# Query and key rows fetched by four transfers a step in place of sixteen

**Profiler page.** The page is one execution under the profiler, slowest core; times in us unless marked ns, Lnnn a source line. Parts: engine busy times, 40 slices in busy tenths (PEclk is TensorE's granted clock), DMA queues, the critical chain, the costliest instruction groups (busy, mean ns, idle before and its releaser), DMA issues. The chain is left out here.

```text
span 1583.9 us, 27285 instructions
## 1 busy us (share of the span) xinstructions
PE 1244.9 (79%) x9888; PEld 549.7 (35%) x9888; DVE 609.1 (38%) x1580; ACT 1225.3 (77%) x1476; POOL 180.3 (11%) x176
## 2 busy tenths in 40 slices
PE   4555388888888888888888888888884937999997
PEld 2333132222222222232222222222223827888654
DVE  4766273322221211155332222112112679566376
ACT  1433399999999999999999999999992610788411
POOL 3112000000000000000000000000000000555475
PEclk9977599999999999999999999999996955899999
DMA  4454342222232330023142233023007320455544
GB/s 138 136 182 146 127 128 70 65 54 54 57 75 57 67 67 2 27 77 106 59 107 54 54 67 67 19 49 67 1 13 256 106 89 1 142 159 157 113 141 143
DMA packets 78743, 138.65 MB, mean 88 GB/s; under 512 B 19888, under 2 KB 43952, under 8 KB 76464
## 3 DMA queue, kind: packets, MB, share of 16 engines
q1 hardware_dynamic: 65168, 112.91, 24.9%
q0 software_dynamic: 8064, 23.08, 5.5%
q10 hardware_dynamic: 5408, 1.26, 0.4%
HBM read 97.35 MB, written 39.85 MB: 87 GB/s over the span
## 5 line engine op out<-in xcount | busy, mean ns | idle before, releaser
L522 ACT ACTIVATE a_probs<-psum 128x1024 f32<-128x1024 f32 x1088 | 999.2, 1130 | 2.6 <-PE psum L655 2.4
L680 PE MATMUL psum<-a_probs,V 128*32 128x512 f32 (+3 forms) x5120 | 582.0, 540 | 2.9 <-DVE a_probs L564 2.6
L564 DVE TENSOR_TENSOR a_probs<-a_probs,a_cap 128x256 f32<-128x256 f32 x512 | 198.9, 423 | 645.0 <-ACT a_probs L522 643.4
L655 PE MATMUL psum<-q_rows,k_rows 32*128 32x512 f32 (+3 forms) x2560 | 276.8, 447 | 179.7 <-ACT a_probs L522 163.4
L655 PEld LDWEIGHTS psum<-q_rows,k_rows 32*128 32x128 f32 x2560 | 116.7, 184 | 600.1 <-ACT a_probs L522 541.7
L680 PEld LDWEIGHTS psum<-a_probs,V 128*32 128x32 f32 x5120 | 111.8, 108 | 156.5 <-issue 136.3
L773 POOL DMA_DIRECT2D xn_rows<-f_xn x8 | 6.3, 784 | 1111.5 <-DVE f_xn L860 1111.5
L1216 ACT COPY work<-W 128x770 f32 x80 | 66.7, 834 | 81.7 <-DVEq L1244 62.8
L1299 PE MATMUL psum<-e_xsT,work 128*128 128x128 f32 x640 | 89.3, 284 | 0.2 <-issue 0.2
L1206 POOL DMA_INDIRECT work<-xn_rows,token x80 | 75.4, 942 | 119.2 <-POOLq L939 64.9
L1299 PEld LDWEIGHTS psum<-e_xsT,work 128*128 128x128 f32 x640 | 79.3, 195 | 4.5 <-issue 1.8
(11 more groups left out here) (144 smaller groups left out, 977.5 us busy)
## 6 DMA issues: line engine op xcount, KB each, us to landing
q_parts<-p_outq SPq DMA_DIRECT2D x64, 256.0 KB
q_rows<-q_parts SPq DMA_DIRECT2D x256, 64.0 KB, 2.5
k_rows<-k_parts SPq DMA_DIRECT2D x64, 256.0 KB, 5.0
k_rows<-k_parts SPq DMA_DIRECT2D x64, 192.0 KB, 3.7
sorted_y<-work SPq DMA_DIRECT2D x80, 128.0 KB
k_rows<-k_parts SPq DMA_DIRECT2D x64, 128.0 KB, 2.4
W<-experts SPq DMA_DIRECT2D x1, 6930.0 KB, 21.3
Y<-x SPq DMA_DIRECT2D x8, 512.0 KB, 3.8
```

Of the source, the lines that this page charges most:

```text
L522: nc.scalar.activation(probs[:, u % P_BUFS], psum[:, s * 2:s * 2 + 2, :], ACT.Exp, scale=SCALE).then_inc(exp_rdy, 1)
L564: done = nc.vector.tensor_tensor(square, square, cap[:, None, :].to_broadcast([P, 2, P]), ALU.min)
L655: done = nc.tensor.matmul(out[:, at:at + BLK - lo], k_rows[TILE_ROWS[head], i * P:(i + 1) * P], q_rows[TILE_ROWS[head], lo:BLK], start=(at ...
L680: done = nc.tensor.matmul(psum[head * VC:(head + 1) * VC, ACC + n % 2, lo:BLK], V4[:, b * QT + i, k, V_AT[h]:V_AT[h] + VC], probs[:, u % P ...
```

**Timings so far.**

| | us |
|---|---|
| median of 3 runs | 1585.42 |
| lowest and highest | 1584.77, 1589.81 |
| time of the profiled execution | 1585.77 |
| span of its profile | 1583.9 |
| ScalarE busy | 1225.3 (77%) |
| TensorE busy | 1244.9 (79%) |
| exponentials, line 522, busy | 999.2 |

**Task.**

```python
k = jnp.repeat(k, rep, axis=1)        # rep = 4: four query heads share a key head
v = jnp.repeat(v, rep, axis=1)
q1, q2 = (q[..., :half], q[..., half:])
k1, k2 = (k[..., :half], k[..., half:])
v1, v2 = (v[..., :half], v[..., half:])
a1 = _causal_attn(q1, k1, v1, scale, mask)
a2 = _causal_attn(q2, k2, v2, scale, mask)
y = jnp.concatenate([a1 - lp * a2, a1 + lp * a2], axis=-1)
...
x = x + attention(layernorm(x))
x = x + experts(layernorm(x))
```

**Patch.** The loop over the four heads is gone. A step fetches each half's query rows by one transfer of 128 rows, whose source has the four heads as its leading dimension, and each half's key rows by one transfer of 128 rows, whose source repeats the 32 rows four times, with the repeat as its leading dimension. The bytes are the same. The count that TensorE waits for follows the number of transfers.

```diff
-        for r in range(REP):
-            eng.dma_start(q_rows[r * ROWS:(r + 1) * ROWS, :].bitcast(F32),
-                          q_src[b * KV_HEADS + k, h, r, :, J * BLK:(J + 1) * BLK]).then_inc(signal[n % 2], 16)
-            eng.dma_start(k_rows[r * ROWS:(r + 1) * ROWS, 0:keys].bitcast(F32),
-                          k_src[b * KV_HEADS + k, h, :, 0:keys]).then_inc(signal[n % 2], 16)
+        eng.dma_start(q_rows[:].bitcast(F32),
+                      q_src[b * KV_HEADS + k, h, :, :, J * BLK:(J + 1) * BLK]).then_inc(signal[n % 2], 16)
+        eng.dma_start(k_rows[:, 0:keys].bitcast(F32),
+                      k_src[b * KV_HEADS + k, h, None, :, 0:keys].to_broadcast([REP, ROWS, keys])
+                      ).then_inc(signal[n % 2], 16)
...
-        ROWS_IN = 2 * (REP + REP) * 16
+        ROWS_IN = 2 * 2 * 16
```

**Forecast.** Attention was taken as bound by ScalarE's exponentials; 1585.4 us plus 39 of stalls, 5 for a slowed TensorE and 8 in projection gave 1637 us, with 8 in 10 between 1593 and 1690.

**After the run.** Run time went up by 2.6%.

The changed kernel takes 1629.33 us (median of 4 runs, 1625.65 to 1631.39) against 1585.89 us for the kernel before in the same comparison. The ratio is 1.0264, with a 95% interval of 1.0247 to 1.0281: slower by about 43 us.

What follows compares the result with a forecast made beforehand.

Steps and rivals of the forecast that it cites:

- What bounds attention: Attention stage: ScalarE's exponentials, 0.92 us each, bound it; loads cost time only if landing after the step before has ended.
- The sign of narrow spread: Row loads: sources led by four use four DMA engines, read from issue times and the skill; slower, chance 0.81.
- The rate: Row loads alone on four DMA engines: 21 GB/s each, 85 GB/s together, so 12.3 us for a first-block step.
- first late load: Attention, first load that lands too late for its step: a stall of 4.6 us.
- The stalls: Attention, waits for late rows: 18 us in the first batch and 21 in the second.
- The step where the second block begins: Attention, start of the second block: a stall of 8 us, from 18.5 us of transfer.
- the third block: Attention, at the third block: a stall of 2.3 us.
- each following first-block step: Attention, every first-block step after the first late load: a stall of 3.1 us.
- TensorE after the stalls: Attention: 5 us added for a TensorE slowed after stalls.
- The first stage: Projection: 2.1 MB on four engines last 25 us instead of 15, holding back stores queued behind: about 8 us more.
- The rival: Sixteen engines still share each transfer, stores come 9 us earlier, lost 5 us return: 1580.3 us; faster given 0.10.

**Why the prediction was right, and where a step failed.**

**The main cause.** The new sources are led by a dimension of 4, and such a transfer runs on 4 of the 16 DMA engines. The rows of a step then arrive later than the step before can hide, and ScalarE, which bounds attention, stands still. It is shown by a kernel with the old sixteen transfers of 32 rows and no repeat, changed only so that each source was led by 4 (rows padded in HBM): it took 1625.4 us, against 1585.9 before and 1629.3 for the change (its loads also took 0.60 us to issue instead of 0.42, which can account for the 5.5 us that it lost in the first stage and for a part of its gaps at first-block steps, but not for its longest gap of 8.79 us, where the last load had been issued 9.4 us before TensorE was released). The opposite kernel, four transfers of 128 rows led by 128, took 1581.5 us. The DMA share stood at 0.24 to 0.27 while rows were awaited, and the packet counts of the queue agree: if each row load adds one packet on each engine that it uses, going from 512 loads on sixteen engines to 128 on four takes away 512 x 16 - 128 x 4 = 7680, and 65168 fell to 57488. One constant fits all six kernels. The Trainium skill, "DMA: Bandwidth & Descriptors", "Why a DMA increments its semaphore by 16 and not by 1", says that a transfer uses the largest number of engines up to 16 that divides the slowest dimension, leaving out those of size 1, of both sides; the packet counts agree with it for sources led by 4, 32 and 128.

**What bounds attention: right.** ScalarE's exponentials kept their 1001 us of work, and in attention the loss came from late rows. Its idle time there went from 2.6 to 36.1 us.

**The sign of narrow spread: right, but its evidence failed.** The prediction drew the number of engines from issue times, as if an issue cost grew with the rows for each engine (0.72 us for a 128-row store, 0.43 for a 32-row load). That step is wrong. A plain source of 128 rows was issued in 0.43 us, like one of 32 rows; the first four loads of 128 rows led by 4 took 0.51 to 0.59, where that reading, carried on to 32 rows for each engine, would have asked about 1.7 us. What agrees with four engines is the DMA share, the packet count and the two kernels above.

**The rate: mis-sized a little.** 85 GB/s was estimated for four engines alone. The stretches show 87 to 100 GB/s, 96 in the 17 us that hold most of the longest wait. For the first late load the estimate was good: TensorE was released 14.2 us after its issue, where the prediction had 12.3 of transfer and 2 of landing.

**The stalls: 39 us were forecast, about 27 measured.** The gaps at which late rows hold ScalarE for a long time are 3.94 and 8.10 us in the first batch, and 3.66, 4.40 and 5.02 in the second; two small ones at later blocks add 0.55 and 1.21. The first late load was put at 4.6 us in each batch and cost 3.94 and 3.66. The step where the second block begins was put at 8 in each and cost 8.10 and 5.02, the third block at 2.3 and cost the two small ones. The step that failed is the 3.1 us for each following first-block step (one in the first batch, two in the second): the step right behind a stall did not stall at all, and only the second of the two in the second batch did, for 4.40. What the forecast missed is that the next load is issued while TensorE still waits. The load of step 3 was issued at 212.43 us, the wait for step 2 ended at 217.44, and the scores of step 2 were done at about 227.2, when the load of step 4 was issued. So the load of step 3 had 14.8 us and not 9.2. By the same reading 8.10 us came behind a step that had not stalled and 5.02 behind one that had. The higher rate helped too.

**TensorE after the stalls: right in kind.** 5 us were allowed for it. The remaining gaps of ScalarE grew from 2.4 to about 9.0 us, most of them 0.66 us long and right behind a stall, where the granted clock was 0.50 and not 1.00 (217.44 to 223 us). In the kernel before, gaps of 0.71 and 0.66 us stand where attention starts, also at a clock of 0.50. The growth is 6.6 us. The exponentials took 1.9 us more, but no run shows that the clock caused it.

**The first stage: right, the size partly by luck.** 8 us were forecast and attention starts 7.8 us later. ScalarE's wait for the stores grew from 7.35 to 13.44 us, which is 6.1 of these; the profiled execution was already about 2 us behind when the first row load was issued (79.20 against 77.21 us). The stores queue behind 2.1 MB on four engines, and single issues of SyncE took up to 3.48 us.

**The rival: right as a rival.** The time with all sixteen engines was put at 1580.3 us, from the about 5 us that the held-up stores were reckoned to cost. Four transfers on sixteen engines took 1581.5 us (ratio 0.9978, 0.9967 to 0.9989), and attention started 4.7 us earlier. The idea of fewer issues was worth that much and no more.

**The total.** 1637 us were forecast and 1629.3 measured, and errors of both signs lie in between: the stalls were put 12 us too high, what follows them in attention 1.6 us too low, or 3.5 with the longer exponentials, and about 2.4 us behind attention were in no term. That the sum came within 8 us is in part luck.

**The halves.** Query rows alone on four engines took 1596.3 us and key rows alone 1606.3. That is 10 + 20 us against 43 for both. A load costs nothing until it is longer than the step that hides it, so the parts need not add up.

**What to carry to other kernels.**

Before merging transfers, look at the leading dimension of both sides as the transfer is issued: a repeat or a head count of 4 in front can cost three quarters of the DMA engines; here it did so with 8 and with 32 rows behind the 4. Fewer issues pay only where the issuing queue delays something that is waited for; here that was one place in the first stage, worth 4 to 5 us. And check the shortest step that hides a load: here 9.2 us against the 14.2 from issue (203.22 us) to TensorE's release (217.44), though over the whole kernel this queue keeps the DMA engines busy only a fifth of the time.

**What the runs showed of the hardware.**

A merged transfer led by 4 is not slow to issue by itself, but behind a queue of them the issuing engine seems to be held back: the fifth to eighth load of the first stage took 1.85 to 3.48 us each, with 0.51 to 0.59 for the first four. With four transfers led by 128 the longest of the eight took 1.37 us.

The rate of one busy DMA engine was not the same in all kernels. The kernel before reads the same 32 key rows four times close together. Two stretches of the load of the same fourth-block step, before and after:

```profile
435.00:443.00 8.00, 6.72 (x72) 2.55 (x72) 2.41 (x7) 8.00 (x10) 0.00 (x0) 1.00 0.97 217
```

```profile
470.00:480.00 10.00, 8.34 (x76) 2.14 (x76) 2.37 (x6) 10.00 (x12) 0.00 (x0) 1.00 0.25 80
```

Sixteen engines gave 217/(16 x 0.97) = 14.0 GB/s each, four gave 80/4 = 20. In the kernel whose key rows are all different, a stretch of fourth-block rows shows

```profile
525.00:530.00 5.00, 4.34 (x40) 1.47 (x40) 1.23 (x4) 5.00 (x7) 0.00 (x0) 1.00 0.87 344
```

or 344/(16 x 0.87) = 24.7 each. Repeated reading of the same rows could be what slows the engines, but these kernels also differ in how much one transfer gives each engine: if rows are shared out evenly, 2 of a load of 32 before and 8 of a load of 128 here. And the kernel with sixteen small transfers led by 4 reads the same key rows four times too, with 8 rows for each of its four engines, and is not slowed, at 103/(16 x 0.26) = 24.8 GB/s each:

```profile
460.00:480.00 20.00, 16.82 (x152) 4.62 (x148) 3.82 (x11) 20.00 (x23) 0.00 (x0) 1.00 0.26 103
```

So the cause stays open. For the change it means that on key-heavy loads a quarter of the engines kept more than a third of the rate (80 of 217 GB/s).
